# A graph-network kernel on one core: a new order for its opening on every engine

**Trace summary.** One profiled execution on the slowest core, in us unless ns is written; L12 is line 12 of the kernel. 1 busy time (PEld: TensorE's weight loads), 2 busy tenths in 40 slices (PEclk: granted clock), 3 DMA queues, 4 the chain that ended last, 5 costly groups with the idle time before them and its releaser, 6 DMA issues.

```text
span 3126.3 us, 53920 instructions
## 1 busy us (share of the span) xinstructions
PE 3048.6 (98%) x14381; PEld 2530.9 (81%) x14381; DVE 2147.0 (69%) x4545; ACT 2137.7 (68%) x3820; POOL 1495.3 (48%) x1294
## 2 busy tenths in 40 slices
PE   4999999999999999999999999999999999998998
PEld 3788888888888888888888888888888888886997
DVE  5666666666666666666666666666666666656987
ACT  3777777777777777777777777777777777763443
POOL 4434444444444444444444444444444443325776
PEclk9999999999999999999999999999999999999999
DMA  3344554445444554445544554445544454438886
GB/s 127 97 105 125 138 141 130 128 128 143 138 125 125 138 143 126 129 127 143 139 122 127 139 143 127 128 128 144 137 125 126 129 133 117 107 85 269 267 261 192
DMA packets 455782, 437.75 MB, mean 140 GB/s; under 512 B 38826, under 2 KB 337344, under 8 KB 455706
## 3 DMA queue, kind: packets, MB, share of 16 engines
q1 hardware_dynamic: 415536, 358.69, 40.9%
q0 software_dynamic: 38304, 76.32, 9.7%
q10 hardware_dynamic: 1866, 1.89, 0.2%
HBM read 213.43 MB, written 224.10 MB: 140 GB/s over the span
## 4 chain that ended last, share of the span: by engine, by line
PE 90%; POOL 3%; issue 2%; DMA 2%; DVE 2%; ACT 1%; DVEq 0%; ACTq 0%; POOLq 0%
PE bank L1764 34%; PE bank L1750 34%; PE bank L1656 10%; PE bank L1775 9%; POOL out L517 2%; PE bank L1783 1%; POOL z_out L502 1%; DMA z_out<-z_table,from_all 1%; PE bank L666 1%; DMA out<-x_res,out_all 1%; PE bank L656 0%; PE bank L1688 0%; DMA nat_i<-in_src 0%; DMA z_table<-z_out 0%; PE bank L1687 0%
## 5 line engine op out<-in xcount | busy, mean ns | idle before, releaser
L918 POOL TENSOR_TENSOR h_lo<-h,h_hi 128x512 fp32r<-128x512 f32 x392 | 508.1, 1296 | 1418.9 <-ACT h_hi L1169 1418.9
L1750 PE MATMUL bank<-a_hi,w_lo 128*128 128x512 f32 x1568 | 617.3, 394 | 0.0
L1764 PE MATMUL bank<-h_hi,w_lo 128*128 128x512 f32 x1568 | 616.8, 393 | 0.0
L1750 PE MATMUL bank<-a_lo,w_hi 128*128 128x512 f32 x1568 | 613.3, 391 | 0.0
L1750 PE MATMUL bank<-a_hi,w_hi 128*128 128x512 f32 x1568 | 613.0, 391 | 0.0
L1764 PE MATMUL bank<-h_lo,w_hi 128*128 128x512 f32 x1568 | 612.7, 391 | 0.0
L1764 PE MATMUL bank<-h_hi,w_hi 128*128 128x512 f32 x1568 | 611.3, 390 | 0.0
L1164 ACT ACTIVATE ex<-ex 128x512 f32<-128x512 f32 x392 | 247.8, 632 | 339.8 <-DVE ex L1487 339.8
L1169 ACT ACTIVATE h_hi<-h 128x512 fp32r<-128x512 f32 x392 | 248.1, 633 | 298.9 <-DVE h L1494 298.9
L1494 DVE SCALAR_TENSOR_TENSOR h<-ex,bank 128x512 f32<-128x512 f32 x392 | 268.9, 686 | 207.2 <-ACT ex L1164 206.2
L1487 DVE TENSOR_SCALAR ex<-bank 128x512 f32<-128x512 f32 x392 | 269.9, 688 | 162.7 <-ACT bank L1159 162.7
(11 more groups left out here) (216 smaller groups left out, 5710.4 us busy)
## 6 DMA issues: line engine op xcount, KB each, us to landing
z_table<-z_out SPq DMA_DIRECT2D x390, 256.0 KB, 4.2
own_table<-own SPq DMA_DIRECT2D x96, 320.0 KB, 2.2
x_in<-in_x SPq DMA_DIRECT2D x98, 256.0 KB, 4.5
x_res<-in_x SPq DMA_DIRECT2D x98, 256.0 KB, 4.2
out<-x_res SPq DMA_DIRECT2D x98, 256.0 KB, 2.1
z_out<-own_table SPq DMA_DIRECT2D x98, 256.0 KB
agg_in<-agg_table SPq DMA_DIRECT2D x95, 256.0 KB, 3.8
hT_table<-h SPq DMA_DIRECT2D x380, 64.0 KB, 2.4
```

Source lines behind the costliest of these rows:

```text
L918: pool.tensor_tensor(h2_lo[:, q, c, :], h2[:, c % 2, :], h2_hi[:, q, c, :].bitcast(F32), ALU.subtract)\
L1750: last = pe.matmul(Y[c % 2][:, :], W[2][a][:, k * H + c * P:k * H + (c + 1) * P], A1[b][:, q, k, :], start=(k == 0 and m == 0), stop=(k == ...
L1764: last = pe.matmul(ZB(n, c)[:, :], W[3][a][:, k * H + c * P:k * H + (c + 1) * P], H2[b][:, q, k, :], start=(k == 0 and m == 0), stop=(k == ...
```

**Starting point.**

| | us |
|---|---|
| median of three runs | 3129.85 (3128.38 to 3131.15) |
| the profiled execution | 3128.19, span 3126.3 |
| TensorE matmul busy | 3048.6 (98%) |
| VectorE, ScalarE, GpSimd busy | 2147.0, 2137.7, 1495.3 |
| mean granted TensorE clock | 0.993 |

**Reference program.**

```python
h = relu(layernorm(x))                                  # x: 50000 x 128
agg = lambda t: t + segment_sum(t[src], dst, 50000)     # 12500 edges, dst sorted
h = elu(relu(agg(h) @ w1 + b1) @ w2 + b2)
x + relu(agg(h) @ w3 + b3) @ w4 + b4
```

**Patch.** The batch's buffers: the second half's gathered rows and normalised rows go to the place where the raw weights of layer 2 lay, and one of tile 2's comparison rows goes to another tile. On SyncE the third node tile is loaded ahead of the weights of layer 3, the key rows and the zeros. On GpSimd the gathers of the second half of the batch come behind the low part of layer 2's weights, which is done in two pieces, and all eight scatters come inside step 0. On VectorE the order check comes before the first comparison, and `out_rows` and `batch_index` come after the first low part of layer 1 and the hidden low part of tile 1. On ScalarE the weights of layer 2 are split ahead of tile 0's norm, and those of layer 3 behind tile 1. On TensorE both direct sums come ahead of layer 1 of tile 0, the batch's first sums come inside step 0, and step 1 begins with layer 3 of tile 0. Step 0 has an order of its own on three engines. Left out of the diff below are the lines that only follow the moved buffers, and what `step` loses of the parts that `step_0` took over; in those lines, VectorE's flip of tile 3 and GpSimd's add of tile 3 also come later within step 1.

```diff
...
     return tile.rearrange("p q f -> p (q f)")
-b_x, b_h, b_row, b_sum = flat(ex2[:, :, :]), flat(h2[:, :, :]), flat(agg_in[:, :, :]), flat(own[:, :, :])
+b_x, b_h = (ex2[:, 0, :], z_out[:, 0, 0:ROWS]), (h2[:, 0, :], z_out[:, 0, ROWS:2 * ROWS])
+b_row, b_sum = flat(agg_in[:, :, :]), flat(own[:, :, :])
...
 n_eq = [[h2_hi[:, 0, t, :] for t in range(3)], [h2_lo[:, 0, t, :] for t in range(4)],
-        [a1_hi[:, 1, 2, :], a1_hi[:, 1, 3, :], a1_lo[:, 1, 2, :], a1_lo[:, 1, 3, :], h2_hi[:, 0, 3, :]]]
+        [a1_hi[:, 1, 2, :], a1_hi[:, 1, 3, :], a1_lo[:, 1, 2, :], a1_lo[:, 1, 3, :], hT_hi[:, 0, :]]]
...
     sp.dma_start(key_rows.rearrange("(t c) -> t c", c=P), nat[0:TE4, 0, :]).then_inc(rows_stored, 16)
-    sp.wait_ge(rows_stored, 16)
-    sp.dma_start(b_row, key_rows[None, 0:E0 * P].broadcast_to([P, E0 * P])).then_inc(b_rows, 16)
...
                      zeros[:, None, :].broadcast_to([P, end - first, ROWS])).then_inc(agg_zeroed[k], 16)
-    sp.wait_ge(pool_const, 3)
-    load_w(sp, 3, w3)
-    zero_rows(0, ZERO_HALF, 0)
...
     sp.dma_start(x_in[:, 0, :], node_rows(x, 2)).then_inc(x_loaded[0], 16)
+    load_w(sp, 3, w3)
+    sp.wait_ge(rows_stored, 16)
+    sp.dma_start(b_row, key_rows[None, 0:E0 * P].broadcast_to([P, E0 * P])).then_inc(b_rows, 16)
+    sp.wait_ge(pool_const, 3)
+    zero_rows(0, ZERO_HALF, 0)
...
         pool.tensor_tensor(b_rstd[:, part], b_mv[:, part, 1], half_neg[:, 0:4], ALU.pow).then_inc(b_root, 1)
-    def low_w(n):
+    def low_w(n, parts=range(KC)):
         pool.wait_ge(w_split, n)
-        for k in range(KC):
+        for k in parts:
...
                                       order[0](w_hi[n][:, part].bitcast(F32)), ALU.subtract)
-        last.then_inc(w_low[n], 1)
+        if KC - 1 in parts:
+            last.then_inc(w_low[n], 1)
     def batch_scatter(o):
         pool.wait_ge(b_act, COPIED if o < 3 else 3 + COPIED)
+        if o == 0:
+            pool.wait_ge(tables, OUT_ROWS)
+            pool.wait_ge(agg_zeroed[0], 16)
...
     node_root(0, 0)
-    batch_gather(4)
-    batch_gather(5)
+    low_w(2, (0, 1))
     node_root(1, 1)
-    batch_gather(6)
-    batch_gather(7)
     batch_root(0)
-    low_w(2)
-    batch_root(1)
+    low_w(2, (2, 3))
+    pool.wait_ge(w_low[2], 1)
+    for o in range(4, E0):
+        batch_gather(o)
...
     pool.wait_ge(tables, REP)
-    pool.wait_ge(agg_zeroed[0], 16)
...
             low_h2(i, 1, q)
+        if late_add:
+            node_add(i + 2, q)
...
         if edges and i == 0:
-            for e in (3, 4, 5):
+            for e in range(3):
...
             gather(o + 1, 1 - q)
-        if edges and i == 0:
-            batch_scatter(6)
-            batch_scatter(7)
...
             low_h2(i, 3, q)
+        if edges and i == 0:
+            for e in range(3, E0):
+                batch_scatter(e)
     with pool.If(general_case > 0):
-        pool.wait_ge(agg_zeroed[1], 16)
-        pool.wait_ge(agg_zeroed[2], 16)
+        batch_root(1)
+        for k in range(3):
+            pool.wait_ge(agg_zeroed[k], 16)
...
     with pool.Else():
-        pool.wait_ge(tables, OUT_ROWS)
-        for o in range(3):
-            batch_scatter(o)
         node_root(2, 0)
         low_w(3)
+        batch_root(1)
...
     split_w(1)
+    split_w(2)
     norm(0, 0, 0)
     norm(0, 0, 1)
-    split_w(2)
...
     batch_h(0)
-    split_w(3)
...
     with act.If(general_case > 0):
+        split_w(3)
...
         upper_hT(0, 0)
-        batch_copy(0)
...
         upper_hT(1, 1)
+        split_w(3)
+    def layer_2(i, c, q):
+        bias_2(i, c)
+        exp_2(i, c)
+        upper_2(i, c, q)
+    def layer_1(n, c, q):
+        relu_1(n, c)
+        upper_1(n, c, q)
+    def step_0():
+        layer_2(0, 0, 0)
+        with act.If(general_case < 1):
+            norm(2, 0, 0)
+            norm(2, 0, 1)
+            batch_copy(0)
+        layer_1(1, 0, 1)
+        layer_2(0, 1, 0)
+        layer_1(1, 1, 1)
+        with act.If(general_case < 1):
+            batch_h(1)
+        layer_2(0, 2, 0)
+        edge_part(act, general_case, edge_h, E0, 0)
+        split_w(4)
+        layer_2(0, 3, 0)
+        layer_1(1, 2, 1)
+        with act.If(general_case < 1):
+            batch_copy(1)
+        layer_1(1, 3, 1)
+        upper_hT(2, 0)
+        norm(3, 1, 0)
+        norm(3, 1, 1)
+        edge_part(act, general_case, edge_sum, E0, 0)
     def step(i, q):
+        if isinstance(i, int) and i == 0:
+            step_0()
+            return
...
     norm(0, 0)
+    order_check()
...
     norm(1, 1)
-    order_check()
-    norm_bias(1, 1)
...
     order_result()
-    batch_bias(0)
-    out_rows()
-    batch_index()
-    batch_low(0)
+    norm_bias(1, 1)
     general_case = is_general(dve)
+    linked = chain[0]
     with dve.If(general_case > 0):
+        batch_bias(0)
+        batch_low(0)
+        out_rows()
+        batch_index()
...
     with dve.If(general_case < 1):
-        batch_stats(1)
+        chain[0] = linked
+        batch_bias(0)
         node_index(1)
+        batch_low(0)
+        norm(2, 0)
         direct(0)
         low_hT(0, 0)
-        batch_bias(1)
+        direct(1)
         low_1(0, 0, 0)
-        low_1(0, 1, 0)
-        low_1(0, 2, 0)
-        low_1(0, 3, 0)
-        direct(1)
+        out_rows()
+        for c in range(1, KC):
+            low_1(0, c, 0)
         low_hT(1, 1)
-        norm(2, 0)
-        node_index(2)
+        batch_index()
         edge_index(E0, E0 % 2)
+    def layer_2(i, c):
+        min_2(i, c)
+        elu_2(i, c)
+    def step_0():
+        layer_2(0, 0)
+        with dve.If(general_case < 1):
+            batch_stats(1)
+            norm_bias(2, 0)
+        low_1(1, 0, 1)
+        layer_2(0, 1)
+        with dve.If(general_case < 1):
+            batch_bias(1)
+            node_index(2)
+        low_1(1, 1, 1)
+        norm(3, 1)
+        edge_part(dve, general_case, edge_stats, E0, 0)
+        with dve.If(general_case > 0):
+            flip_h(2, 0)
+        layer_2(0, 2)
+        with dve.If(general_case < 1):
+            batch_low(1)
+        edge_part(dve, general_case, edge_bias, E0, 0)
+        norm_bias(3, 1)
+        layer_2(0, 3)
+        edge_part(dve, general_case, edge_low, E0, 0)
+        with dve.If(general_case < 1):
+            direct(2)
+        low_1(1, 2, 1)
+        low_1(1, 3, 1)
+        low_hT(2, 0)
+        low_w(4)
+        edge_part(dve, general_case, edge_index, E0 + 1, 1)
     def step(i, q):
+        if isinstance(i, int) and i == 0:
+            step_0()
+            return
...
     pe.transpose(Y[0][:, 0:TE4], nat[0:TE4, 3, :], ident[0:TE4, 0:TE4]).then_inc(turned, 1)
-    pe.wait_ge(nat_ready, OUT_NAT)
-    pe.transpose(Y[1][:, 0:TE4], nat[0:TE4, 3, :], ident[0:TE4, 0:TE4]).then_inc(turned, 1)
+    def out_transpose():
+        pe.wait_ge(nat_ready, OUT_NAT)
+        pe.transpose(Y[1][:, 0:TE4], nat[0:TE4, 3, :], ident[0:TE4, 0:TE4]).then_inc(turned, 1)
...
         turn_h0(0, 0)
-        pe.wait_ge(tables, OUT_ROWS)
         turn_h0(1, 1)
         direct_sum(0)
-        batch_first(True)
+        direct_sum(1)
         for c in range(KC):
             layer1(0, c, 0)
-        direct_sum(1)
+        out_transpose()
...
         batch_rest(True)
+    def step_0():
+        layer2(0, 0, 0)
+        pe.wait_ge(tables, OUT_ROWS)
+        layer2(0, 1, 0)
+        with pe.If(general_case < 1):
+            batch_first(True)
+        layer1(1, 0, 1)
+        layer2(0, 2, 0)
+        layer1(1, 1, 1)
+        layer2(0, 3, 0)
+        with pe.If(general_case < 1):
+            second_part()
+        layer1(1, 2, 1)
+        layer1(1, 3, 1)
+        edge_part(pe, general_case, edge_product(-2), E0, 0)
     def step(i, q):
+        if isinstance(i, int) and i == 0:
+            step_0()
+            return
         for c in range(KC):
-            if isinstance(i, int) and i == 0:
+            first = isinstance(i, int) and i == 1 and c == 0
+            if first:
+                pe.wait_ge(hT_loaded[0], filled(2, 0))
+                layer3(0, 0, 1 - q)
+            if exists(i + 1):
+                layer1(i + 1, c, 1 - q)
+            if exists(i):
                 layer2(i, c, q)
-                layer1(i + 1, c, 1 - q)
-                if c == 1:
-                    with pe.If(general_case < 1):
-                        second_part()
-            else:
-                if exists(i + 1):
-                    layer1(i + 1, c, 1 - q)
-                if exists(i):
-                    layer2(i, c, q)
-            if exists(i - 1):
+            if exists(i - 1) and not first:
...
```

More of the change, by code:

```diff
@@ L921, in batch_gather @@
             def batch_gather(o):
-                pool.indirect_dma_start(b_x[:, o * D:(o + 1) * D], None, x,
+                pool.indirect_dma_start(b_x[o // 4][:, o % 4 * D:(o % 4 + 1) * D], None, x,
                                         bass.IndirectOffsetOnAxis(ap=src_all[:, o:o + 1], axis=0))\
@@ L1009, in step @@
                 o = i + E0
```

(39 more changed lines are left out.)

**After the run.** Faster: a run takes 0.59% less time than it did.

| | before | after |
|---|---|---|
| median, us | 3130.09 (4 runs, 3128.38 to 3131.15) | 3111.85 (4 runs, 3110.41 to 3112.30) |
| the profiled execution, its span, us | 3128.19, 3126.3 | 3112.24, 3110.3 |
| TensorE matmul busy, us | 3048.6 | 3048.8 |

The ratio is 0.9941, with a 95% interval of 0.9929 to 0.9954: 18.2 us less. TensorE's busy time is the same, so what went is its waiting, and all of it lies ahead of step 2. These are TensorE's rows after, from its timeline (columns as in the earlier trace rows); shown are the first matmuls of the parts that answer to the earlier trace rows, and every wait of 1 us or more between layer 1 of tile 0 and step 2.

The account below looks back on a forecast made before the run. The prediction took TensorE to bound the kernel once it streams, from about 91 us on, so savings in the opening stay. Its terms, 8 - 3.5 + 3.5 + 5 + 3 = 16 us, gave 3114 us, range 3107 to 3122.

Parts of the forecast that it names:

- First term: Ahead of layer 1: output rows and equality tables moved behind VectorE's first low part; layer 1 8 us earlier, minus 3.5.
- The charge: Output-row work between layer 1's first and second low part on VectorE holds layer 2 some 3.5 us: minus 3.5.
- Second term: Step 0: the 10.89 us wait goes as tile 2 is normalised earlier; waits of about 4 and 3.5 remain: gain 3.5.
- Third term: Ahead of step 1: layer 3 of tile 0, ready by then, leads in place of waits of 1.53 and 4.42 us: gain 5.
- The clock: In the opening, shorter gaps on TensorE should give back most of the slow clock: 3 us.
- way to slower: GpSimd's eight scatters and third root delay low parts for leading layer 3; 16 us eaten, some 5 more, 3135 us; slower 0.07.

**Why the prediction was right, and where its steps missed.**

The forecast was 3114 us, faster by 16; measured were 3111.85 us, faster by 18.2. The main cause of the gain is the order of the work on engines that each go through their program in order: TensorE's waits in the opening shrank, in two places (here step 0 runs from the start of layer 2 of tile 0 to the start of step 1). Ahead of layer 2 of tile 0 it gained 7.97 us, in step 0 another 9.30, and the rest of the opening changed by 0.06. Two kernels with one of these undone show it: with the output rows and the equality tables put back on VectorE ahead of the first batch half's low part the kernel took 3119.10 us, 7.2 more; with tile 2 and the second batch half put back on TensorE ahead of the last two chunks of layer 2 it took 3121.88, 10.0 more. The moved loads and zeros are not the cause: in the old order the kernel took 3113.35 us. The moves on ScalarE and GpSimd were not undone by themselves, so their share is open.

**First term: layer 1 some 8 us earlier because tables leave VectorE's path, 3.5 us given back where the output rows now stand.** The mechanism was right: the low part that the direct sums wait for starts at 28.86 us instead of 35.03, and layer 1 is 7.24 us earlier; with the tables put back TensorE waits 5.64 us for that low part and layer 1 starts at 40.29 instead of 33.49. The charge was mis-sized. The output rows' five tiny steps took 0.14 to 1.20 us each before, three of them 1.12 us or more, beside GpSimd's low part of the weights. In their new place GpSimd is idle, none takes more than 0.16 us, and layer 2 is held by 0.87 us ahead of its first matmul and 0.22 behind its third, 1.1 instead of 3.5. Put back beside the pass, the step of 0.15 us took 1.13 again. The Trainium skill, "SBUF — State Buffer", section "Who interferes with whom", says that a VectorE instruction with two inputs in SBUF contends with a GpSimd instruction that reads SBUF, and calls the shared pair of ports an exclusive lock; the trace agrees, 1.12 us beside the weight pass and 0.15 without, for the same step. The sum for layer 2 was 4.5 us and is 7.97; the second direct sum, now ahead of layer 1, also no longer stands between layer 1 and layer 2 (8 matmuls, 1.83 us), which I did not count.

**Second term: the wait of 10.89 us for tile 2 replaced by about 4 us and about 3.5 us, a gain of 3.5.** The two new waits are where they were said to be: 3.99 us for the second ELU, and 1.21 us for the second half's low part. The first came out as forecast, the second was mis-sized, so this term gave 10.89 - 5.20 = 5.69 us. What makes room for it is that TensorE has layer 2's last two chunks ahead of tile 2, not the earlier norm alone, as the prediction put it: with the norm early and only those chunks back behind, TensorE waited 3.08 and 8.83 us there. "PSUM — Partial Sum Buffer" of the Trainium skill, section "Engine vs sequencer instructions", says that matmuls start and complete in program order; these rows agree, with layer 2 standing unissued through 8.83 us.

**Third term: 5 us from the waits ahead of step 1, because layer 3 leads, and 3 us of clock.** The waits of 1.53 and 4.42 us became one of 1.44, a gain of 4.51, near the 5 forecast. But layer 3's lead earns little of that: with it taken away the kernel took 3113.12 us, 1.3 more, and only some 0.7 us of that arises behind step 0, since the wait for tile 2 is only 2.01 us by then. The clock was the step that failed. Step 0's slow stretch stayed: after the 3.99 us wait 12 matmuls took 5.29 us (53.79 to 59.08) where 12 at full clock take 2.75, some 2.5 us lost; before, it was 2.4 (tile 2's 8 transposes took 2.04 us and the 8 direct sums behind them 3.55, now 1.28 and 1.95). Nor would a faster clock have helped there, as the next wait took up the difference. In two of the kernels, the one with the loads in the old order and the one without the lead, 7 matmuls ran slow instead of 12, and the wait for the second half's low part was 2.29 and 2.27 us instead of 1.21; from layer 2's first matmul to the edge product that closes step 0 they took 31.47 and 31.53 us, the changed kernel 31.48. So the second wait that came out 2.3 us short and the clock that did not come back in step 0 are one thing: what the slow matmuls cost there, the wait behind them cost less.

The slow stretch at the start of step 1 did go, some 2.1 us (10 matmuls from 86.49 to 90.92, 4.43 us instead of 2.29), but in its place TensorE waited 2.35 us for layer 4's low part where it had waited 0.62, and step 1 took 29.86 us against 29.92. About half of that new wait comes from GpSimd's scatters: ScalarE stood 4.03 us until they had landed, and with its copy moved behind, the wait was 1.21 us. That is a small form of the way to slower that the prediction named, with the scatters holding ScalarE instead of GpSimd's low parts. The prediction had put all eight scatters ahead of the low parts that the leading layer 3 needs; only three stand there, five come behind the last of them, and layer 3 started without a wait.

In step 0 the waits fell from 18.15 to 7.07 us, that is by 11.08: 5.69 and 4.51 as above, and 0.88 in smaller ones. The step became only 9.30 us shorter because the first half's batch sums (12 small matmuls, 1.29 us) now lie inside it, and by some 0.5 us that no row explains. The gain ahead of layer 2 was forecast too small by 3.5 us (4.5, measured 7.97) and the gain behind it too large by 2.1 (11.5, measured 9.36); that the two nearly cancel, and the time came out within 2.2 us, is partly luck.

**What to carry to other kernels.**

Where engines run in order and one of them is the bottleneck, look in its timeline for the work that stood ready behind a wait, and put that ahead of the wait; here two chunks of layer 2 were worth 10 us. On the engine that feeds it, let the operand that is waited for go ahead of tables that nobody needs yet: 7 us for the same instructions in another order. A slow clock ahead of a wait for another engine need not cost anything: step 0 took as long with 7 slow matmuls as with 12. And a tiny instruction is not priced by its own length but by what runs beside it: the same step took 1.12 us and 0.15.

**What the runs showed of the hardware.**

TensorE's clock after a short wait did not come out the same way in executions that are alike. Behind the same wait for layer 4's low part the changed kernel (2.35 us, to 84.15) kept the full granted clock. With the tables put back (2.34 us, to 90.23) and with the loads in the old order (2.34 us, to 84.95) the clock fell to its lower level, 1.2 of 2.4 GHz, for a few microseconds. The windows right behind the wait, of the changed kernel, of the one with the tables put back, and of the one with the loads in the old order:

```profile
86.00:88.00 2.00, 2.00 (x11) 1.63 (x10) 1.31 (x2) 1.29 (x2) 0.56 (x1) 1.00 0.21 24
```

```profile
92.00:94.00 2.00, 2.00 (x7) 1.59 (x6) 1.31 (x2) 1.24 (x3) 0.49 (x1) 0.54 0.25 27
```

```profile
86.00:88.00 2.00, 2.00 (x6) 1.52 (x6) 1.30 (x3) 1.12 (x2) 0.00 (x0) 0.50 0.36 33
```

The last three numbers are the granted clock, the DMA's share and GB/s: 11 matmuls start in 2 us at 1.00, and 7 and 6 at 0.54 and 0.50. From the start of step 1 to the wait the matmuls were the same in the three and ran at a granted clock of 1.00. Step 1 took 31.29 and 31.05 us where the clock fell and 29.86 where it did not, so a saving that hangs on the clock behind one such wait (1.4 and 1.2 us here) should not be booked from one trace. What decides it is open; no run here tells it apart.
